# The last expert layer in 39 slots instead of 46: a region of rows for each expert, chunks scattered one by one

## What was changed

Each expert gets a fixed region of 16 blocks of 128 rows in `slots_in` (128 blocks and one spare), filled with zero rows ahead of time, in an earlier stage than before, from a tile in `xn`. There are three groups: chunk 0, chunks 1 and 2, chunk 3. A running count for each expert (`taken`) carries the position on, so groups share blocks. There are 39 slots; two tables, one after the second group and one after the third, give each slot its expert and its block: the first 17 slots are blocks that the first three chunks alone fill. Each slot loads its own rows. The chains of chunks 0 to 2 run in later chunks' steps; the last chunk's `dt`, `db` and `out` run ahead of the first slot. The reciprocal of the attention's denominators is taken after a transpose (`dt`, `db`) for all chunks. Outputs of 32 slots are awaited for the pairs of chunks 0 to 2, and all pairs are added after the slots. The diff, cut:

```diff
-GROUPS = 2
-GT = NT // GROUPS
-GS = (2 * GT * P + E1 * (P - 1)) // P
-SLOTS = GROUPS * GS
+GTS = (TPC, 2 * TPC, TPC)
+GROUPS = len(GTS)
+EARLY = GTS[0] + GTS[1]
+
+
+FIRST = (2 * EARLY * P - E1 * (P - 1) + P - 1) // P
+SLOTS = (2 * T + E1 * (P - 1)) // P
+IDS = ((0, FIRST), (FIRST, SLOTS))
+OPEN_END = 2 * EARLY + E1
+BLOCKS = E1 * NT
+EMPTY_ROWS = 8
...
                   (1, 2): [("klow", 3), ("v", 3)]}
-        behind = {(2, NC * 3 - 1): [("div", 0)], (0, 0): [("elu", 3), ("t", 2)], (0, 1): [("stat", 3)], (0, 2): [("rows1", 3)], (0, 3): [("t", 3)]}
...
-        follow = {0: [("div", 1), ("out", 0)], 1: [("out", 1)], 2: [("rows", 0), ("rows", 1)], 3: [("tr", 0), ("tr", 1)],
-                  4: [("logit", 0), ("logit", 1), ("choose", 0), ("rows2", 0)], 5: [("choose", 1), ("rows2", 1)],
-                  6: [("choose", 2)], 7: [("rank", 0)], 9: [("div", 2)], 11: [("out", 2)], 12: [("rows", 2)], 13: [("tr", 2), ("rows2", 2)], 14: [("logit", 2)]}
+        behind = {(0, 0): [("elu", 3), ("t", 2)], (0, 1): [("stat", 3)], (0, 2): [("rows1", 3)], (0, 3): [("t", 3)]}
+
+
+        chain_units = {(1, 1): [("dt", 0)], (1, 2): [("db", 0)], (1, 3): [("out", 0), ("stats", 0)],
+                       (1, 7): [("rows", 0)], (2, 1): [("tr", 0)], (2, 2): [("rows2", 0)], (2, 3): [("logit", 0)],
+                       (2, 7): [("dt", 1)], (2, 8): [("db", 1)], (2, 11): [("choose", 0)],
+                       (3, 0): [("dt", 2), ("out", 1), ("db", 2), ("exp", 0)],
+                       (3, 1): [("out", 2), ("stats", 1), ("stats", 2), ("weigh", 0)],
+                       (3, 2): [("rows", 1), ("rows", 2), ("rank", 0)], (3, 4): [("tr", 1), ("tr", 2)],
+                       (3, 5): [("logit", 1), ("logit", 2), ("choose", 1), ("rows2", 1), ("rows2", 2)],
+                       (3, 6): [("exp", 1), ("weigh", 1)], (3, 7): [("rank", 1)]}
...
         PREPARE_AT = {(0, 1): 0, (0, 2): 1, (0, 3): 2, (1, 2): 3, (1, 5): 4, (2, 4): 5, (2, 8): 6, (3, 4): 7}
-        PAIRS_AT = 38
-        OUT_FIRST = 10
+        OUT_FIRST = 8
...
-        STEPS_AT = {7: (0, 2), 8: (2, 8), 9: (8, 14), 10: (14, CHOSEN), 11: (CHOSEN, CHOSEN + 6), 12: (CHOSEN + 6, PLACED)}
+        STEPS_AT = {2: (0, 5), 3: (5, CHOSEN), 4: (CHOSEN, WEIGHED), 5: (WEIGHED, POSITIONED), 6: (POSITIONED, 38),
+                    7: (38, ROUTE_STEPS[2])}
...
+            sp.wait_ge(s_made, 1)
+            whole_tiles = BLOCKS // EMPTY_ROWS
+            sp.dma_start(slots_in[0:BLOCKS * P, :].rearrange("(k p b) w -> p k (b w)", p=P, b=EMPTY_ROWS),
+                         empty_rows.rearrange("p b w -> p (b w)").unsqueeze(1).broadcast_to([P, whole_tiles, EMPTY_ROWS * RW])
+                         ).then_inc(s_empty, 16)
+            sp.dma_start(slots_in[BLOCKS * P:(BLOCKS + 1) * P, :], empty_rows[:, 0, :]).then_inc(s_empty, 16)
...
             def load_first(n):
 
-                g = n // GS
-                if n % GS == 0:
-                    sp.wait_ge(s_route, (g + 1) * ROUTE_STEPS)
+                g = 0 if n < FIRST else 1
+                i = n - IDS[g][0]
+                if i == 0:
+                    sp.wait_ge(s_route, EXPERTS_KNOWN[g])
                 if n >= WB:
                     sp.wait_ge(s_h3, n - WB + 1)
-                e = sp.value_load(expert_i[g][0:1, n % GS:n % GS + 1], min_val=0, max_val=E1 - 1)
+                e = sp.value_load(expert_i[g][0:1, i:i + 1], min_val=0, max_val=E1 - 1)
                 sp.dma_start(w13[n % WB], w_split[bass.ds(e, 1), :, :].rearrange("a p (n w) -> (a p) n w", n=2)
                              ).then_inc(s_w13l[n % WB], 16)
 
-            def load_batch(b):
-
-                n0, n1, home = BATCHES[b]
-                if b % NB == 0:
-                    sp.wait_ge(s_in[b // NB], 16 * 2 * GT)
-                if b >= NB:
-                    sp.wait_ge(s_sT, BATCHES[b - NB][1])
-                sp.dma_start(home[:, 0:RW * (n1 - n0)].rearrange("p (s w) -> p s w", w=RW),
-                             slots_in[P * n0:P * n1, :].rearrange("(s p) w -> p s w", p=P)).then_inc(s_xr[b % NB], 16)
+            blocks_in = slots_in.rearrange("(b p) w -> b p w", p=P)
+
+            def load_slot_rows(n):
+
+                g = 0 if n < FIRST else 1
+                i = n - IDS[g][0]
+                if i == 0:
+                    sp.wait_ge(s_route, BLOCKS_KNOWN[g])
+                    sp.wait_ge(s_in[g], 16 * 2 * (EARLY, NT - EARLY)[g])
+                if n >= XB:
+                    sp.wait_ge(s_sT, n - XB + 1)
+                b = sp.value_load(block_i[g][0:1, i:i + 1], min_val=0, max_val=BLOCKS)
+                sp.dma_start(slot_rows(n), blocks_in[bass.ds(b, 1), :, :].rearrange("a p w -> (a p) w")).then_inc(s_xr[n % XB], 16)
 
             def load_pairs(g):
 
-                sp.wait_ge(s_scat[g], 16 * GS)
-                for c in range(2 * g, 2 * g + 2):
+                sp.wait_ge(s_scat[g], 16 * (OPEN_END, SLOTS - OPEN_END)[g])
+                for c in (range(NC - 1), range(NC - 1, NC))[g]:
                     src = slots_out[2 * P * TPC * c:2 * P * TPC * (c + 1), :]
                     sp.dma_start(pair_rows(c).rearrange("p (t w) -> p t w", t=TPC),
                                  src.rearrange("(t p n) d -> p t (n d)", t=TPC, n=2)).then_inc(s_pair[g], 16)
@@ -747,20 +774,19 @@
                 load_first(n)
             sp.wait_ge(s_negT, NC)
             sp.wait_ge(s_od, NC - 1)
-            for b in range(NB):
-                load_batch(b)
...
+            for n in range(XB):
+                load_slot_rows(n)
             for n in range(WB, SLOTS):
                 load_first(n)
-                if n == GS + WB - 2:
-                    for b in range(NB, 2 * NB):
-                        load_batch(b)
-                if n == PAIRS_AT:
-                    load_pairs(0)
-            store(0)
-            store(1)
+                if n - ROWS_BEHIND_FIRST >= XB:
+                    load_slot_rows(n - ROWS_BEHIND_FIRST)
+            for n in range(SLOTS - ROWS_BEHIND_FIRST, SLOTS):
+                load_slot_rows(n)
+            load_pairs(0)
+            for c in range(NC - 1):
+                store(c)
             load_pairs(1)
-            store(2)
-            store(3)
+            store(NC - 1)
...
+            def scatter_group(g):
+                pool.wait_ge(s_route, ROUTE_BASE[g] + POSITIONED)
+                for t in range(GTS[g]):
+                    for which in range(2):
+                        scatter_rows(g, t, which)
+
...
-            residual(2)
-            router_root(3)
-            residual(3)
+            pool.wait_ge(s_fn2, NC - 1)
+            scatter_group(1)
+            router_root(NC - 1)
+            pool.wait_ge(s_fn, NC)
+            chain(pool.tensor_copy(second_rows[:, TILES[2], 0:D], first_rows[:, TILES[2], 0:D]))
+            for c in range(NC):
+                residual(c)
             for n in range(OUT_FIRST):
                 scatter_output(n)
-            pool.wait_ge(s_fn2, NC)
-            pool.wait_ge(s_route, 2 * ROUTE_STEPS)
-            for t in range(GT):
-                for which in range(2):
-                    scatter_rows(1, t, which)
+            scatter_group(2)
             for n in range(OUT_FIRST, SLOTS):
                 scatter_output(n)
...
+            for what in ("dt", "db", "out"):
+                unit((what, NC - 1))
             slot_transpose(0)
             for k in range(SLOTS + 2):
                 if k + 1 < SLOTS:
                     slot_transpose(k + 1)
-                if k == 7:
-                    pe.wait_ge(s_rmf, unit_no[("tr", NC - 1)] + 1)
-                    unit(("logit", NC - 1))
-                if k == 11:
-                    unit(("rank", 1))
                 if k < SLOTS:
                     hidden1(k)
                 if k == 0:
-                    unit(("dt", NC - 1))
+                    unit(("tr", NC - 1))
                 if k == 1:
-                    unit(("db", NC - 1))
-                if k == 2:
-                    unit(("out", NC - 1))
-                if k == 5:
-                    unit(("tr", NC - 1))
+                    unit(("logit", NC - 1))
+                if k == 4:
+                    unit(("rank", 2))
...
                 elif what[0] == "dt":
-                    chain(dve.reciprocal(inverse, ps[:, bank, :].rearrange("p (q h d) -> p q h d", q=TPC, h=NH)[:, :, :, 0]))
+                    inverse = ps[:, bank, :].rearrange("p (q h d) -> p q h d", q=TPC, h=NH)[:, :, :, 0]
+                    chain(dve.reciprocal(inverse, inverse))
                     dve.tensor_copy(inverse_rows.rearrange("p (q h d) -> p q h d", q=TPC, h=NH),
                                     inverse.unsqueeze(3).broadcast_to([P, TPC, NH, HD])).then_inc(s_rmf, 1)
                 elif what[0] == "db":
-                    dve.tensor_tensor(yT[:, NC - 1, :], ps[:, bank, :], o_sb[NC - 1], ALU.mult).then_inc(s_rmf, 1)
-                elif what[0] == "div":
-                    divide(what[1])
+                    c = what[1]
```

(172 more changed lines are left out.)

326 lines of the change are left out of this document (164 added, 162 removed).

## The program it belongs to

```python
    def _L1_ffn_ref(x, ln1_w, ln2_w, wq, wk, wv, wo, router_w, w1, w2, w3):
        ...
        att = jax.nn.softmax(scores, axis=-1)
        y = jnp.einsum('bhts,bhsd->bhtd', att, v).transpose(0, 2, 1, 3).reshape(Bx, Tx, Cx)
        x = x + y @ wo.T
        flat = _rmsnorm(x, ln2_w).reshape(-1, Cx)
        probs = jax.nn.softmax(flat @ router_w.T, axis=-1)
        tp, ti = jax.lax.top_k(probs, TOPK)
        tp = tp / (jnp.sum(tp, axis=-1, keepdims=True) + 1e-09)
        weights = jnp.sum(tp[..., None] * jax.nn.one_hot(ti, NE, dtype=flat.dtype), axis=1)
        out = jnp.zeros_like(flat)
        for e in range(NE):
            hh = jax.nn.silu(flat @ w1[e].T) * (flat @ w3[e].T)
            out = out + weights[:, e:e + 1] * (hh @ w2[e].T)
        return x + out.reshape(Bx, Tx, Cx)
```

## Where the time went without the edit

| what | value |
|---|---|
| median of 3 runs | 654.2 us (650.73 to 654.47) |
| the profiled execution's own time | 651.76 us |
| its span | 650.0 us |
| PE busy | 526.9 us, 81% of the span |
| DVE busy | 436.9 us, 67% |
| ACT busy | 331.0 us, 51% |
| POOL busy | 262.9 us, 40% |
| DMA | 79.77 MB, mean 123 GB/s |

### Its profile

The page is one execution under the profiler, slowest core; times in us unless marked ns, Lnnn a source line. Parts: engine busy times, 40 slices in busy tenths (PEclk is TensorE's granted clock), DMA queues, the critical chain, the costliest instruction groups (busy, mean ns, idle before and its releaser), DMA issues.

```text
span 650.0 us, 12292 instructions
## 1 busy us (share of the span) xinstructions
PE 526.9 (81%) x4025; PEld 297.2 (46%) x4025; DVE 436.9 (67%) x1024; ACT 331.0 (51%) x571; POOL 262.9 (40%) x286
## 2 busy tenths in 40 slices
PE   2999968699997999878777889976977874379991
PEld 2533324477776454434222223232224763269980
DVE  7988847879999466675946969991712572146671
ACT  0878967569995011101534536636754751146760
POOL 3000014035464223032645979951453426535551
PEclk9999975899999999985957999997998987588995
DMA  8999952000000600119933220030145534177843
GB/s 311 408 420 422 363 185 85 1 18 22 29 17 0 143 0 14 40 42 224 78 78 79 65 56 1 1 77 1 48 145 141 149 111 128 44 227 210 272 139 113
DMA packets 57734, 79.77 MB, mean 123 GB/s; under 512 B 13632, under 2 KB 51056, under 8 KB 53328
## 3 DMA queue, kind: packets, MB, share of 16 engines
q1 hardware_dynamic: 53728, 73.71, 37.8%
q0 software_dynamic: 2496, 5.15, 2.3%
q10 hardware_dynamic: 1456, 0.22, 0.2%
HBM read 64.63 MB, written 12.05 MB: 118 GB/s over the span
## 4 chain that ended last, share of the span: by engine, by line
PE 44%; DVE 13%; issue 13%; SPq 4%; ACT 4%; DMA 3%; POOL 1%; DVEq 0%; POOLq 0%; ACTq 0%
PE ps L1437 8%; PE ps L1713 7%; PE ps L1365 6%; PE ps L1348 5%; DVE A L2174 5%; PE ps L1735 4%; PE ps L1612 3%; PE ps L1514 2%; PE ps L1604 2%; SPq L667 2%; PE ps L1462 1%; ACT A L1170 1%; PE ps L1697 1%; DVE A L2271 1%; DMA A<-R 1%
## 5 line engine op out<-in xcount | busy, mean ns | idle before, releaser
L2174 DVE TENSOR_REDUCE A<-ps 128x1 f32<-128x512 f32 (+3 forms) x160 | 86.0, 603 | 10.5 <-PE ps L1514 9.4
L1170 ACT ACTIVATE A<-ps 128x1024 f32<-128x1024 f32 (+3 forms) x80 | 67.5, 890 | 39.2 <-PE ps L1604 34.9
L897 POOL TENSOR_TENSOR G<-G,A 128x1024 f32<-128x1024 f32 (+3 forms) x40 | 73.9, 1886 | 20.2 <-ACT A L1170 20.1
L1713 PE MATMUL ps<-A 128*128 128x128 f16 (+1 forms) x828 | 60.4, 229 | 10.4 <-issue 10.4
L1271 PE MATMUL ps<-R,G 128*128 128x512 f32 x128 | 59.2, 605 | 2.0 <-ACT R L996 1.1
L1437 PE MATMUL ps<-A,G 128*128 128x512 f32 x128 | 60.1, 601 | 0.0
L1713 PEld LDWEIGHTS ps<-A 128*128 128x128 f16 (+1 forms) x828 | 53.7, 107 | 13.0 <-issue 12.5
L1514 PE MATMUL ps<-A 96*128 96x512 f16 (+3 forms) x160 | 51.4, 381 | 5.8 <-DVE A L2174 4.6
L1365 PE MATMUL ps<-R 128*128 128x128 f16 x768 | 49.3, 222 | 8.1 <-DVE x L1934 5.8
L1365 PEld LDWEIGHTS ps<-R 128*128 128x128 f16 x768 | 46.3, 99 | 15.6 <-issue 6.6
L1604 PE MATMUL ps<-A 97*128 97x512 f16 (+3 forms) x160 | 44.9, 378 | 9.8 <-ACT A L1170 9.3
(11 more groups left out here) (267 smaller groups left out, 971.1 us busy)
## 6 DMA issues: line engine op xcount, KB each, us to landing
A<-in_adj_t SPq DMA_DIRECT2D x16, 1024.0 KB, 17.4
A<-w_split SPq DMA_DIRECT2D x46, 341.0 KB
R<-in_adj_in SPq DMA_DIRECT2D x7, 1024.0 KB, 7.7
xn<-in_adj_in SPq DMA_DIRECT2D x5, 1024.0 KB, 12.8
xT<-in_adj_in SPq DMA_DIRECT2D x4, 1024.0 KB, 12.6
slots_in<-R SPq DMA_DIRECT2D x1, 2944.0 KB, 19.4
A<-in_f_w SPq DMA_DIRECT2D x16, 170.5 KB
w_split<-A SPq DMA_DIRECT2D x8, 341.0 KB, 5.2
```

Of the source, the lines that this page charges most:

```text
L897: pool.tensor_tensor(total, total, probabilities(n, pair)[:, :, t0:CW], ALU.add).then_inc(s_sum, 1)
L1170: act.activation(probabilities(n, pair)[:, :, t0:CW], ps[:, 2 * pair:2 * pair + 2, t0:CW], ACT.Exp, scale=1.0 / (SQ * SQ * float(HD) ** 0. ...
L1713: last = pe.matmul(ps[0:w, bank + n % 2, P * k:P * k + P], w13[n % WB][:, part, o:o + w], a, start=i == 0, stop=i == 2, skip_group_check=True)
L2174: dve.reduce_max(pm[:, h, t % TPC, b:b + 1], ps[:, bank, 0:width], AX_X).then_inc(s_rmf, 1)
```

## On the chip

Slower: a run takes 1.8% more time than it did.

| | before | after |
|---|---|---|
| median | 652.8 us (10 runs) | 665.8 us (10 runs) |
| ratio after / before, 95% interval | | 1.0178, 1.0135 to 1.0221 |
| the profiled execution's own time | 651.76 us | 660.27 us |
| its span | 650.0 us | 658.5 us |
| last matmul of attention starts | 493.8 us | 503.8 us |

The kernel became slower. By the two profiled executions (8.5 us apart) the slots start 17.5 us later, and seven slots fewer give only 8.3 us back: 38 intervals at 124.4 us are 3.27 us each, where 45 took 2.95, and where the steady pace of before is 1.945.

What follows compares the result with a forecast made beforehand. TensorE was taken to set the pace only when unheld, with a chain of waits of 1.945 us a slot. Start near 505, plus 74 and 16, gave 595; 21 more gave span 616, time about 620 us, between 603 and 640.

Steps and rivals of the forecast that it cites:

- the first slot start at 505 us: Start of the slots: division and projection, some 5 us, and two more in attention put the first slot near 505.
- 90 us for the 38 intervals: First to last slot: 38 x 1.945 = 74 us plus 16 us of stalls, putting the last slot at 595.
- 21 us behind it: Behind the last slot's first products: 19 us before, 21 with more pairs added late.
- the steady pace of 1.945 us a slot: Slots: the chain of waits goes between first products at 1.945 us each, kept for all 38 intervals.
- the stalls 16 us instead of 45: Between slots: the wait around eight scatters, a slow restart and the units between slots, 16 us instead of 45.
- two more microseconds for attention: Attention steps: chain units placed in them add two us on the path before the first slot.
- The strongest way to the other side: SP queue: two transfers with two table reads per slot might pace slots at 3.6 us, giving 668 us; slower had chance 0.04.
- Half the late scatters, half their stall: Last group's scatters on GpSimd: they fall from 16 to 8, half of 20.1 us, shrinking the stall around them.
- slots without rows: Around the second group's 16 scatters before: most of about 45 us of stalls, while that group's slots have no rows.
- The last chunk's division and projection ahead of the first slot: Between attention and the first slot: added on the path, some 5 us.

## Looking back

### Why the prediction was wrong

The prediction was 620 us, faster by 5%; the kernel came out at 665.8 us against 652.8 before, slower by 1.8%. Its sum had the first slot start at 505 us, 90 us for the 38 intervals to the last slot, and 21 us behind it. The profile after has 515.9, 124.4 and 18.2. So the slots are the term that failed, by 34 us, and the start, by 11. Two things that the change brought in cost more than the seven slots give, and the prediction had neither in its sum.

- **Main cause: the loads of the rows, one by one, in the order in which the change puts them.** The prediction kept the steady pace of 1.945 us a slot and gave the stalls 16 us instead of 45. In the changed kernel the slots ran at about 3.1 us in their late part, and the stalls came to 50.5 us (124.4 us for 38 intervals, less 73.9 at the steady pace). The row load of a slot stands in the queue behind the weight load for the slot three further on, and that waits for products six slots back from its own: so a slot's rows are asked for only when the slot three ahead of it has its first products, and from there to the transpose are 4.9 us. With the rows asked for three slots earlier, and nothing else changed, the kernel took 649.0 us instead of 665.8, ratio 0.9942 to the kernel before. With the rows in six large loads from fixed blocks, the late slots went at 1.944 us and the kernel took 646.2. The step that failed is the steady pace for all slots, which needs loads that keep ahead of TensorE; the diff had what decides it, how far ahead each load is asked for.
- **Second cause: sixteen scatters in one train beside attention.** The prediction let the first slot start near 505 us, with two more microseconds for attention; attention's last matmul came 10 us later than before, and the slot started at 515.9. The change groups chunks 1 and 2, and their sixteen scatters went out in 20.4 us without a break, where the kernel before had a gap of 5 us behind the sixth. Three steps of attention took 25.7 us then, where others take 2.83 each. With three waits put into the train, and nothing else changed, the first slot started at 502.6 us and the kernel took 653.2 us, ratio 0.9992 (the kernel before took 655.1 on that chip); with both edits 635.3 us, ratio 0.9759. The two add: 4.2% of the time before, against the 1.8% that the change lost. Either one alone brings the kernel to the time before or below.
- **The strongest way to the other side** was named: the queue that issues two loads and two table reads for each slot, at 3.6 us a slot and 668 us in all; for any slower outcome the chance was 0.04. No row of the profile before stood behind the 3.6. The place was right, the mechanism not quite: the queue's own work is about 2.5 us a slot, as the kernel with the rows asked for earlier shows; the pace of 3.1 was a loop of the queue, the load and TensorE that waited for each other in turn. That the time came out near 668 is luck, since the scatters are in it too. The chance was far too small: the kernel before loads its rows in batches, and the diff shows that the changed one no longer does.
- **Half the late scatters, half their stall:** this held. The train takes 10.1 us instead of 20.1; the slots around it took 27.1 us for two in the profile before, and 10.8 for one in the profile after. The reason given was wrong: the prediction put this stall down to slots without rows, but the slots held up, the 16th and 17th of 46 before and the 13th of 39 after, need none of the rows that are being scattered. With the eight left out, on top of the earlier row loads, the time fell by 10.2 us (649.0 to 638.8).
- **The 16 us for all stalls were too few even without the row loads.** With the rows in six large loads the 38 intervals still took 105.5 us, 31.6 over the steady pace, all of it ahead of the late slots. The eight scatters are a part of it; the rest was not taken apart.
- **The last chunk's division and projection ahead of the first slot** were given 5 us. Behind attention's last matmul the first products start 12.1 us later, against 4.5 before, so the term is 7.6. Moving the first two slots ahead took 4.9 us off that, but in its profile the slots behind took 5.0 longer: 663.6 us, not told apart from 665.8.
- **The end** was near the prediction: 18.2 us behind the last slot's first products, predicted 21.
- **What is left:** with both edits the kernel is at 635.3 us, 15 over the prediction. In its profile the first slot starts at 507.7 us, 2.7 later than predicted, the slots take 108.6 us, 18.6 more, and the end is 4 shorter. The parts of this that the runs show are the queue's work in the late slots and the late scatters; the rest was not taken apart.

### What to carry to other kernels

When a load is put in a queue behind another one that waits for the compute, count how many slots ahead of its use it is asked for, and hold the compute in between against the time from the ask to the use: here one turn of the loop took 6.26 us for two slots, whose work takes 3.9 at the steady pace. When large loads become one load for each slot, add up the issuing queue's own work for a slot (here about 2.5 us against TensorE's 1.945). And a run of back-to-back scatters beside other engines' work had a price here that their own engine didn't show: look at the busy time of the others in that stretch, and break the run up.

### What the runs showed of the hardware

A train of indirect scatters from GpSimd holds up engines that don't wait for it. In the changed kernel, between 466 and 494 us, ScalarE rested for up to 10.6 us and TensorE had 80 matmuls, 16.2 us of work in 28 us; with three pauses of some 2 us in the train, and nothing else changed, it had 170 and 24.0 us. In the slots, matmuls came one to three at a time, 0.4 to 1.3 us apart, while eight scatters ran, and with the scatters left out they came without gaps. The transfer engines were not full: their share was 0.45 in the first stretch, and 0.37 with the pauses.

What stops the engines is not settled. One guess is the fetch of instructions, as no instruction packet moved in the changed kernel's trace between 466 and 490 us:

```profile
q1 hardware_dynamic: 1635, 2.10, 36.0%
q0 software_dynamic: 512, 1.07, 12.3%
```

In the kernel with pauses and earlier rows one did, in the same stretch:

```profile
q8 instruction: 1, 0.02, 0.2%
```

The Trainium skill (Runtime: NRT & Kernel Launch, Instruction fetch mechanics) says that an engine's instructions are refilled in blocks of 16 KiB by transfers of its own queue. The trace agrees in the size for one of the two instruction queues: the changed kernel's q8 moved 30 packets and 0.49 MB, 16.3 KB each; its q14 moved 25 of 8 KB. But the order of events speaks against the guess: ScalarE goes on at 489.03 us and TensorE at 490.11, and the next instruction packet moves only between 494 and 495 us; and with the pauses attention kept its pace from 466 to 480 us without a packet too. So the engines were not shown to wait for instructions, and the cause stays open.
